# GpSimd's additions put on VectorE, and loads, statistics and roots moved between the stages of a four-layer graph and expert network

## The chip, the cores and the metric

The kernel runs on one core of one Trainium2 chip. The metric is the device time of one execution in microseconds (us), lower being better; each kernel is run several times and the median is taken. Engines: TensorE (PE, and PEld for its weight loads), VectorE (DVE), ScalarE (ACT), GpSimd (POOL), and SyncE (SP), which here only starts DMAs. Matmuls read SBUF and write PSUM.

## The reference

3125 rows of 256 float32 values and 50000 edges (`src`, `dst`, a weight each) go through four layers, each with a layer norm in front and a residual around it:

```
x = x + gnn0(norm(x))    # three static graph sums of 64 columns with relu, plus a dynamic sum
                         # x[dst] * (gelu(x W1 + b1) W2 + b2)[src]; then (static + dynamic | skip) W_aggr + b
x = x + ffn0(norm(x))    # each row to its best of 8 experts (256 -> 1024 -> 256), capacity limited
x = x + gnn1(norm(x))    # two weighted graph convolutions, norm 1/sqrt(deg), batch norm, relu
x = x + ffn1(norm(x))    # each row to its best 2 of 8 experts (256 -> 512 -> 256), gelu
```

`deg` in `gnn1` is the sum of the edge weights that arrive at a row, plus 1; its inverse root (`dinv`) scales both ends of each edge. The graph sums are done as dense matmuls with matrices of counts or weights that the kernel builds from the edges.

## The kernel before, in words

The rows lie in T = 25 tiles of P = 125 rows. The kernel is a row of stages, each with its own buffers and semaphores; between two stages stand a barrier of all engines, a clearing of the semaphores, and a barrier. Within a stage the order of the work on each engine is written out by hand, and every dependency is a semaphore. `move` (line 79) starts two DMAs, for partitions 0 to 111 and the rest. The stages that the change touches:

- **Sorting the edges** (`sort_edges`). J = 18 rounds place the edges: VectorE makes for each round j the one-hot tensors `value` (L401) and `place` (L428) into two buffers, TensorE has 25 matmuls (L331) per round on them. Among the rounds' matmuls TensorE spreads 51 pieces of the small gelu network (`beside`, L284 to L304) in slots of 5 matmuls, from round FROM to round TILL (3 to 16, 70 slots); ScalarE turns their results over (L228, L234, L240, L241), after normalising x (L221). The same 64 columns of x are also split into three bf16 parts: ScalarE copies each part (L224, L232), GpSimd subtracts it from what is left (L199, L202). After the last round VectorE and ScalarE write the slots out (L156).
- **The static sums** (`static_sums`), three times 25 steps; in the first of them GpSimd forms the weights of the dynamic part from `h`, `b2` and `dyn` (L1092, L1094), used at the stage's end.
- **The last sums** (`last_sums`). Step k: 25 matmuls into one of two PSUM buffers (L1269); VectorE's `update` (a reduce L1293 and two operations, L1296, L1299) gives a tile of h. From step FROM = 16 on TensorE follows each step's matmuls with three tiles of an output multiply (transpose L1248, ScalarE's copy L1285, matmul L1254), into a ring of RING = 4 PSUM buffers; `multiply(q)` waits until the addition of tile q - 4 has read its buffer. VectorE adds the results to `xr` (`add`, L1310) in the same step, and first makes `xr` = x + skip for five tiles at a time (`base`, L1305). The bias is put on `skip` by GpSimd (L1239), five operations that wait for the loads of `skip`.
- **The first routing** (`route_first`) begins with `layer_norm`: 25 `bn_stats` (L682), the mean and variance chain, then the normalised rows and the gate.
- **The first experts** (`first_experts`): GpSimd gathers the rows of one expert (L1813), TensorE turns and multiplies them, SP loads the weights of expert e + 2 when e is done with its buffers.
- **The second graph layer** (`second_gnn`): SP loads `later`, the experts' results, in five moves, then strips of the weight matrix (125 x 2000 float32) into a ring of five; GpSimd adds the identity on the diagonal block of each strip (L2017). VectorE makes `dinv` (L2155 to L2162, with ScalarE's root at L660 and a TensorE transpose at L2075), adds `later` to `xr` (L2168), takes statistics (L2171) and makes the messages (L2188). ScalarE first issues ten loads of weights and columns, then stores `dinv` to DRAM, waits for that, loads it back as a row for all partitions (L2031) and takes the root of the variance (L2034). The matmuls (L2132) need a strip with its identity, and the messages of its rows.
- **The second routing** (`route_second`): SP loads gains, gate and the experts' bias table `b2_all` (1 MB) and then 16 weight blocks of 512 KB for the next stage. VectorE and TensorE wait for the first five loads together (`small_in`, 80) before anything else; then `layer_norm` (L682 to L707), the gate and the ranking follow. `b2_all` is used in the next stage.

## Time and profile before

| | us |
|---|---|
| median of 3 runs | 2071.79 (2071.18 to 2074.78) |
| the profiled execution | 2075.83 |
| its span in the trace | 2074.0 |
| busy: PE, DVE, ACT, POOL | 1715.3, 959.1, 514.7, 373.0 |

The profile comes from one execution. Its span is the time from the first to the last instruction, the execution's own time is a little longer, and the runs' median is that of other executions. Times in the trace count from the span's start. A row of the timeline gives the start, the duration, the engine, the line of the kernel and the operation, with output and inputs by name; xN means N instructions in one row, and the brackets hold the engine's idle time before, with what released it. The granted clock is 1.00 at 2.4 GHz and 0.50 at 1.2 GHz.

### The profile page before, as it was taken

How to read it: one execution, taken by the hardware profiler on the slowest of the kernel's cores; microseconds unless marked ns; L12 is line 12 of the kernel's file. 1: busy time of each engine (PE TensorE's matmuls, PEld its weight loads, DVE VectorE, ACT ScalarE, POOL GpSimd, SP SyncE). 2: the span in 40 equal slices, each digit the busy share in tenths (PEclk: the TensorE clock that was granted, in tenths of full speed). 3: DMA queues.
4: the chain of work that ended last, by engine and by line, in shares of the span. 5: the costliest groups of instructions: out<-in, count | busy, mean ns of one | idle time of the engine just before them, and what ended most of it. 6: DMA issues, size and time to landing. Idle time of an engine off the chain costs nothing. (4 is left out here: it accounts for less than half of the span.)

```text
span 2074.0 us, 31185 instructions
## 1 busy us (share of the span) xinstructions
PE 1715.3 (83%) x10397; PEld 1187.6 (57%) x10397; DVE 959.1 (46%) x2147; ACT 514.7 (25%) x1213; POOL 373.0 (18%) x449
## 2 busy tenths in 40 slices
PE   3788999967898658999669999999999523999990
PEld 3678999966898535666434445555444312556660
DVE  8988899966675752544450001010100455333334
ACT  3327888862110021112120000000000111222220
POOL 0102233311002004332100000000000000455550
PEclk7899999988999868999889999999999856999995
DMA  4113444440015132332195534435655070122216
GB/s 81 36 42 118 138 138 136 140 133 6 25 40 128 54 111 82 107 97 81 41 246 152 144 101 109 120 99 158 167 153 135 0 233 21 49 59 57 59 47 186
DMA packets 118920, 208.83 MB, mean 101 GB/s; under 512 B 31776, under 2 KB 94901, under 8 KB 118430
## 3 DMA queue, kind: packets, MB, share of 16 engines
q1 hardware_dynamic: 88501, 177.92, 30.9%
q0 software_dynamic: 25056, 23.92, 4.3%
q10 hardware_dynamic: 5250, 5.54, 1.0%
q8 instruction: 65, 1.06, 0.2%
q14 instruction: 48, 0.39, 0.1%
HBM read 141.46 MB, written 68.19 MB: 101 GB/s over the span
## 5 line engine op out<-in xcount | busy, mean ns | idle before, releaser
L2132 PE MATMUL bank_w<-strips_w,room_w 125*128 125x500 f32 (+1 forms) x700 | 266.0, 541 | 17.8 <-POOL strips_w L2017 15.9
L2132 PE MATMUL bank_w<-strips_w,later_w 125*128 125x500 f32 (+1 forms) x700 | 264.1, 539 | 3.2 <-DVE aggT_w L2195 1.6
L2132 PEld LDWEIGHTS bank_w<-strips_w,room_w 125*128 125x128 f32 x700 | 127.1, 191 | 158.9 <-issue 158.3
L2132 PEld LDWEIGHTS bank_w<-strips_w,later_w 125*128 125x128 f32 x700 | 126.0, 190 | 141.6 <-issue 139.7
L819 DVE TENSOR_TENSOR hot_b<-hot_b,marks 125x1512 bf16<-125x1512 bf16 (+1 forms) x175 | 151.0, 863 | 23.1 <-DVE hot_b L812 0.9
L913 PE MATMUL p_cw<-hot_b 125*125 125x252 bf16 x625 | 151.9, 278 | 7.0 <-ACT counts L864 1.9
L916 PE MATMUL p_cw<-hot_b 125*125 125x126 bf16 x1250 | 150.9, 220 | 0.0
L916 PEld LDWEIGHTS p_cw<-hot_b 125*125 125x125 bf16 x1250 | 145.6, 138 | 0.0
L848 POOL COPY degs_now<-marks 125x16 bf16 (+3 forms) x175 | 89.3, 510 | 272.8 <-PE p_cw L916 194.4
L1875 PE MATMUL p_out_f<-w_first,hid_f 128*125 128x256 f32 x512 | 112.6, 381 | 0.8 <-ACT hid_f L1891 0.8
L2629 ACT ACTIVATE hidT_v<-p_h_v,b_v 128x125 f32<-128x125 f32 x232 | 65.7, 366 | 187.8 <-PE p_h_v L2588 187.7
L1864 PE MATMUL p_hid_f<-xT_f,w_first 128*128 128x500 f32 x256 | 111.4, 594 | 0.9 <-DVE xT_f L1908 0.9
L2017 POOL TENSOR_TENSOR strips_w<-strips_w,ident 125x125 f32<-125x125 f32 x50 | 22.7, 455 | 496.8 <-DMA strips_w<-weights_dram 496.8
L2577 PE MATMUL p_up_v<-w_all,xT_v 128*125 x232 | 111.1, 602 | 0.7 <-DVE xT_v L2642 0.6
L2599 PE MATMUL p_y_v<-w_all,hidT_v 128*125 x464 | 109.9, 379 | 1.8 <-ACT hidT_v L2629 1.8
L812 DVE TENSOR_TENSOR hot_b<-marks,iota 125x1008 bf16<-125x1008 bf16 (+1 forms) x175 | 109.4, 625 | 4.0 <-PE p_cw L916 2.4
L1875 PEld LDWEIGHTS p_out_f<-w_first,hid_f 128*125 128x125 f32 x512 | 95.5, 188 | 16.5 <-ACT hid_f L1891 1.6
L860 ACT CAST countT<-p_t 125x504 bf16<-125x504 f32 (+1 forms) x175 | 96.4, 551 | 6.3 <-PE p_t L904 6.2
L868 ACT COPY h<-p_cw 125x500 f32<-125x500 f32 (+1 forms) x175 | 94.0, 537 | 15.8 <-DMA weights_dram<-h 15.0
L904 PE MATMUL p_t<-hot_b 125*125 125x126 bf16 x625 | 96.7, 249 | 0.0
L2537 POOL DMA_INDIRECT rows_v<-xn_dram,row_at x58 | 73.6, 1269 | 112.0 <-SPq L2525 94.6
L913 PEld LDWEIGHTS p_cw<-hot_b 125*125 125x125 bf16 x625 | 86.6, 139 | 12.2 <-issue 6.7
(433 smaller groups left out, 2726.9 us busy)
## 6 DMA issues: line engine op xcount, KB each, us to landing
strips_w<-weights_dram SPq DMA_DIRECT2D x50, 875.0 KB
strips_w<-weights_dram SPq DMA_DIRECT2D x50, 492.2 KB
weights_dram<-h SPq DMA_DIRECT2D x100, 218.8 KB
w_first<-in_L_ffn_w_dram SPq DMA_DIRECT2D x16, 1024.0 KB
weights_dram<-h SPq DMA_DIRECT2D x75, 164.1 KB
w_all<-in_L_ffn_W_dram SPq DMA_DIRECT2D x16, 512.0 KB
y_u<-results_dram SPq DMA_DIRECT2D x10, 560.0 KB
strips_w<-weights_dram SPq DMA_DIRECT2D x50, 101.6 KB
```

What stands on the lines that cost most here:

```text
L812: V.tensor_tensor(hot[:, r, 0:2 * k * C].rearrange("p (q h z) -> p q h z", q=2 * k, z=2), ids[:, :, None, :].to_broadcast(two), g.iota[:P, ...
L819: V.tensor_tensor(hot[:, r, 2 * k * C:5 * k * C].rearrange("p (a u h z) -> p a u h z", a=3, u=k, z=2), hot[:, r, k * C:2 * k * C].rearrang ...
L860: nc.scalar.copy(turned[:, r, 0:k, :].rearrange("p u e -> p (u e)"), p_t[r][:P, 0:k * C]).then_inc(ev_t, 1)
L868: nc.scalar.copy(strip[:, r, 0:k, :], p_cw[r][:, 0:k, C:C + P]).then_inc(ev_w, 1)
L904: mm = nc.tensor.matmul(p_t[r][:P, u * C:(u + 1) * C], now[:, 1, u, 0:P], now[:, 0, u, :], start=True, stop=True)
L913: nc.tensor.matmul(p_cw[r][:, u, 0:2 * C], source, now[:, 1:3, u, :], start=True, stop=False, skip_group_check=True)
L916: mm = nc.tensor.matmul(p_cw[r][:, u, C:2 * C], source, now[:, f, u, :], start=False, stop=f == 4, skip_group_check=True)
L1864: mm = nc.tensor.matmul(p_hid[n % 3][:, 0:CP], w1[:, k, f, m * 128:(m + 1) * 128], xT[:, k, f, :], start=(f == 0), stop=(f == F - 1))
L1875: mm = nc.tensor.matmul(p_out[n % 2][0:P, 0:D], hid[:, k, m, u * P:(u + 1) * P], w2[:, k, m, :], start=(m == 0), stop=(m == M1 - 1))
L2132: mm = nc.tensor.matmul(bank[2 * c + f][:, 0:k * P], rows[:, s, f * 128:(f + 1) * 128], strips[:, n % RING, lo:lo + k * P], start=(s == 0) ...
L2577: mm = nc.tensor.matmul(p_up[b][0:P, :], xT[:, b, f, :], g.w1_all[:, bass.ds(e, 1), f, :].rearrange("p a o -> p (a o)"), start=(f == 0), s ...
L2599: mm = nc.tensor.matmul(p_y[b][0:P, 0:D], hidT[:, b, m, :], w, start=(m == 0), stop=(m == M2 - 1))
```

## The change

GpSimd keeps no arithmetic in sorting, first static sum and last sums: its two subtracts go to VectorE behind `place` of rounds 6 and 10, its two operations of the first static sum ahead of VectorE's first update, its five additions into VectorE's steps of the last sums (`share`). ScalarE copies the first part of x after the second group of network pieces, the others after the fifth and eighth. The network's pieces span rounds 2 to 17. In the last sums VectorE's step k has `update(k)`, then one `share` or `base`, then the additions of step k - 1, each followed by the statistics of the tile before (`measure`), so that `route_first` takes none. In `first_experts` the chain of `dinv`, its store, the loads of the second layer's weights and columns, and, behind the last expert weights, the first five strips are put; their buffers and semaphores live until `second_gnn` ends, behind which stand one more clearing and barrier. `route_second` waits for the gains before the scaling, for the gate's weights before the gate, and loads `b2_all` behind the experts' weights, on whose semaphore it counts.

```diff
@@ -195,11 +195,6 @@
-                pool.wait_ge(part_ready, 1)
-                G.tensor_tensor(rest[:], x[:, :, 0:C0], g.xparts[:, :, 0, :], ALU.subtract).then_inc(rest_ready, 1)
-                pool.wait_ge(part_ready, 2)
-                pool.wait_ge(rest_ready, 1)
-                G.tensor_tensor(rest[:], rest[:], g.xparts[:, :, 1, :], ALU.subtract).then_inc(rest_ready, 1)
...
@@ -220,16 +215,16 @@
-                act.wait_ge(normal, T)
-                A.copy(g.xparts[:, :, 0, :], x[:, :, 0:C0]).then_inc(part_ready, 1)
...
-                    if q in (2, 4):
-                        act.wait_ge(rest_ready, q // 2)
-                        A.copy(g.xparts[:, :, q // 2, :], rest[:]).then_inc(part_ready, 1)
+                    if q == 1:
+                        A.copy(g.xparts[:, :, 0, :], x[:, :, 0:C0]).then_inc(part_ready, 1)
+                    if q in (4, 7):
+                        act.wait_ge(rest_ready, q // 3)
+                        A.copy(g.xparts[:, :, q // 3, :], rest[:]).then_inc(part_ready, 1)
...
@@ -315,7 +310,7 @@
-                FROM, TILL = 3, J - 1
+                FROM, TILL = 2, J
...
@@ -441,6 +436,13 @@
+                    if j == 6:
+                        dve.wait_ge(part_ready, 1)
+                        V.tensor_tensor(rest[:], x[:, :, 0:C0], g.xparts[:, :, 0, :], ALU.subtract).then_inc(rest_ready, 1)
+                    if j == 10:
+                        dve.wait_ge(part_ready, 2)
+                        dve.wait_ge(rest_ready, 1)
+                        V.tensor_tensor(rest[:], rest[:], g.xparts[:, :, 1, :], ALU.subtract).then_inc(rest_ready, 1)
...
@@ -671,16 +673,19 @@
-               halfway=None):
+               halfway=None, scale_in=None, measured=False):
...
-    with dve.Fori(0, T // FEW) as m:
-        for u in range(FEW):
-            V.bn_stats(one(stats, m * FEW + u), one(x, m * FEW + u)).then_inc(rows_done, 1)
-    dve.wait_ge(rows_done, T)
+    if measured:
+        dve.sem_inc(rows_done, T)
+    else:
+        with dve.Fori(0, T // FEW) as m:
+            for u in range(FEW):
+                V.bn_stats(one(stats, m * FEW + u), one(x, m * FEW + u)).then_inc(rows_done, 1)
+        dve.wait_ge(rows_done, T)
...
@@ -691,6 +696,8 @@
+    if scale_in is not None:
+        dve.wait_ge(scale_in, 32)
...
@@ -1088,11 +1096,6 @@
-                if i == 0:
-                    nc.gpsimd.tensor_tensor(g.h[:], g.h[:], g.b2[:, None, :].to_broadcast([P, T, C0]), ALU.add).then_inc(cleared, 1)
-                    pool.wait_ge(cleared, 1)
-                    nc.gpsimd.tensor_tensor(g.dyn[:], g.dyn[:], g.h[:], ALU.mult).then_inc(cleared, 1)
-                    pool.wait_ge(cleared, 2)
...
@@ -1191,8 +1194,14 @@
+                if i == 0:
+                    V.tensor_tensor(g.h[:], g.h[:], g.b2[:, None, :].to_broadcast([P, T, C0]), ALU.add).then_inc(weighted, 1)
+                    dve.wait_ge(weighted, 1)
+                    V.tensor_tensor(g.dyn[:], g.dyn[:], g.h[:], ALU.mult).then_inc(weighted, 1)
...
+                if i == 0:
+                    dve.wait_ge(weighted, 2)
...
@@ -1230,14 +1239,6 @@
-            @block.gpsimd
-            def _(pool):
-                pool.wait_ge(ba_in, 16)
-                for c in range(NM):
-                    pool.wait_ge(skip_in[c], 32)
-                    nc.gpsimd.tensor_tensor(skip[:, part(c), :], skip[:, part(c), :],
-                                            ba[:, None, :].to_broadcast([P, FEW, D]), ALU.add).then_inc(skipped, 1)
...
@@ -1299,6 +1300,11 @@
+                def share(c):
+                    dve.wait_ge(skip_in[c], 32)
+                    V.tensor_tensor(skip[:, part(c), :], skip[:, part(c), :], ba[:, None, :].to_broadcast([P, FEW, D]),
+                                    ALU.add).then_inc(skipped, 1)
...
@@ -1310,20 +1316,28 @@
+                def measure(q):
+                    dve.wait_ge(out_read, q + 1)
+                    V.bn_stats(g.stats[:, q, :], xr[:, q, :]).then_inc(measured, 1)
+                dve.wait_ge(ba_in, 16)
...
-                    for q in tiles(k):
-                        while bases * FEW <= q:
-                            base(bases)
-                            bases += 1
+                    if k >= FROM - 2 and (k - FROM) % 2 == 0 and bases < NM:
+                        share(bases)
+                    elif k >= FROM - 1 and bases < NM:
+                        base(bases)
+                        bases += 1
+                    for q in tiles(k - 1):
...
-                while bases < NM:
-                    base(bases)
-                    bases += 1
-                for q in range(begun(T - 1), T):
+                        if q > 0:
+                            measure(q - 1)
+                for q in range(begun(T - 2), T):
...
-                dve.wait_ge(out_read, T)
+                    measure(q - 1)
+                measure(T - 1)
+                dve.wait_ge(measured, T)
...
@@ -1687,7 +1702,7 @@
-                layer_norm(nc, dve, step, g.xr, xn, stats, small, rows_done, var_ready, root_done)
+                layer_norm(nc, dve, step, g.xr, xn, stats, small, rows_done, var_ready, root_done, measured=True)
...
@@ -1790,16 +1805,30 @@
+                sp.wait_ge(dinv_read, 1)
+                sp.dma_start(g.dinv.rearrange("(t p) -> t p", p=P), dinv_t[:]).then_inc(dinv_out, 16)
+                for i, name in enumerate((g.L1_gnn_W1, g.L1_gnn_W2)):
+                    sp.dma_start(g.w_gnn[i][:], name.rearrange("(f i) o -> i f o", i=128)).then_inc(g.gnn_in, 16)
+                for i, name in enumerate((g.L1_gnn_b1, g.L1_gnn_b2, g.L1_gnn_gamma, g.L1_gnn_beta)):
+                    for f in range(F):
+                        sp.dma_start(g.cols_gnn[:, i, f:f + 1], name[f * 128:(f + 1) * 128, None]).then_inc(g.gnn_in, 16)
...
+                for s in range(STRIPS):
+                    move(sp, g.strips[:, s, :], g.weights[s * P:(s + 1) * P, 0:16 * P], g.strip_in[s])
+                sp.wait_ge(dinv_out, 16)
...
@@ -1849,8 +1878,11 @@
+                pe.wait_ge(dinv_ready, 1)
+                nc.tensor.transpose(p_out[1][0:T, 0:P], dinv[:], g.ident[0:P, 0:P]).then_inc(dinv_turned, 1)
...
+                pe.wait_ge(dinv_read, 1)
...
@@ -1907,6 +1939,14 @@
+                step(V.tensor_reduce(dinv[:], g.deg[:, :, 0:3], AX.X, ALU.add))
+                step(V.tensor_scalar_add(dinv[:], dinv[:], 1.0))
+                step(V.tensor_scalar(real[:], dinv[:], 0.0, None, ALU.is_gt))
+                V.tensor_scalar_max(dinv[:], dinv[:], 1e-30).then_inc(deg_ready, 1)
+                inverse_root(nc, dve, step, dinv[:], rooted[:], tmp[:], deg_rooted)
+                V.tensor_tensor(dinv[:], dinv[:], real[:], ALU.mult).then_inc(dinv_ready, 1)
+                dve.wait_ge(dinv_turned, 1)
+                V.tensor_copy(dinv_t[:], p_out[1][0:T, 0:P]).then_inc(dinv_read, 1)
...
@@ -1914,6 +1954,8 @@
+                    if e == 0:
+                        dve.wait_ge(ahead_in, 16 * 7)
...
@@ -1957,26 +1999,20 @@
-        strips = sb("strips_w", [P, RING, 16 * P], F32)
+        strips, dinv, w, cols = g.strips, g.dinv_w, g.w_gnn, g.cols_gnn
...
@@ -2002,8 +2038,9 @@
-                        if n >= RING:
-                            sp.wait_ge(strip_used, n - RING + 1)
+                        if n < RING:
+                            continue
+                        sp.wait_ge(strip_used, n - RING + 1)
...
@@ -2019,15 +2056,6 @@
-                for i, name in enumerate((g.L1_gnn_W1, g.L1_gnn_W2)):
-                    act.dma_start(w[i][:], name.rearrange("(f i) o -> i f o", i=128)).then_inc(w_in, 16)
-                for i, name in enumerate((g.L1_gnn_b1, g.L1_gnn_b2, g.L1_gnn_gamma, g.L1_gnn_beta)):
-                    for f in range(F):
-                        act.dma_start(cols[:, i, f:f + 1], name[f * 128:(f + 1) * 128, None]).then_inc(w_in, 16)
-                root(nc, act, dinv[:], rooted[:], deg_ready, deg_rooted)
-                act.wait_ge(dinv_read, 1)
-                act.dma_start(g.dinv.rearrange("(t p) -> t p", p=P), dinv_t[:]).then_inc(dinv_out, 16)
-                act.wait_ge(dinv_out, 16)
...
@@ -2323,13 +2339,14 @@
-                    sp.dma_start(gb[:, k, :], v[None, :].to_broadcast([P, D])).then_inc(small_in, 16)
-                sp.dma_start(wr[:], g.L1_ffn_Wr.rearrange("(f i) e -> i f e", i=128)).then_inc(small_in, 16)
-                sp.dma_start(br[:], g.L1_ffn_br[None, :].to_broadcast([P, NE])).then_inc(small_in, 16)
-                sp.dma_start(g.b2_all[:], g.L1_ffn_b2[None, :, :].to_broadcast([P, NE, D])).then_inc(small_in, 16)
+                    sp.dma_start(gb[:, k, :], v[None, :].to_broadcast([P, D])).then_inc(gamma_in, 16)
+                sp.dma_start(wr[:], g.L1_ffn_Wr.rearrange("(f i) e -> i f e", i=128)).then_inc(wr_in, 16)
+                sp.dma_start(br[:], g.L1_ffn_br[None, :].to_broadcast([P, NE])).then_inc(wr_in, 16)
...
+                for lo, hi in PARTS:
+                    sp.dma_start(g.b2_all[lo:hi], g.L1_ffn_b2[None, :, :].to_broadcast([hi - lo, NE, D])).then_inc(w_all_in, 16)
...
@@ -2374,7 +2391,7 @@
-                pe.wait_ge(small_in, 80)
+                pe.wait_ge(wr_in, 32)
...
@@ -2416,9 +2433,9 @@
-                dve.wait_ge(small_in, 80)
...
-                           halfway)
+                           halfway, scale_in=gamma_in)
+                dve.wait_ge(wr_in, 32)
...
@@ -2715,7 +2732,7 @@
-                pe.wait_ge(w_all_in, NE * 32)
+                pe.wait_ge(w_all_in, NE * 32 + 32)
...
@@ -2757,6 +2774,7 @@
+        g.stats = keep(whole, "stats", [P, T, 6], F32)
...
@@ -2784,17 +2802,25 @@
+        with ExitStack() as graph:
+            g.strips, g.dinv_w = keep(graph, "strips_w", [P, STRIPS, 16 * P], F32), keep(graph, "dinv_w", [P, T], F32)
+            g.w_gnn = [keep(graph, f"w{i}_w", [128, F, D], F32) for i in range(2)]
+            g.cols_gnn = keep(graph, "cols_w", [128, 4, F], F32)
+            g.strip_in = [nc.alloc_semaphore(name=unique(f"strip_in{k}")) for k in range(STRIPS)]
+            g.gnn_in = nc.alloc_semaphore(name=unique("gnn_in"))
+            with ExitStack() as slots:
...
+                route_first(nc, g, ahead_in)
+                first_experts(nc, g, ahead_in)
+                nc.clear_and_free_semaphores([ahead_in])
+                nc.all_engine_barrier()
+            second_gnn(nc, g)
+            nc.clear_and_free_semaphores(g.strip_in + [g.gnn_in])
...
-        second_gnn(nc, g)
...
```

## Rows read from the trace of the kernel before

**Rows 1.** Timeline, sorting: start, duration, engine, line, operation [idle before <- releaser].

```profile
42.95 12.40 ACT L221 ACTIVATE x_in<-x_in,small 125x256 f32<-125x256 f32 x25 [7.89 <-DVE small L436]
...
53.74 2.93 PE L331 MATMUL bank_a<-value_a,place_a 125*125 125x125 bf16 x25 [2.46 <-DVE place_a L428]
...
56.99 3.21 POOL L199 TENSOR_TENSOR left<-x_in,xparts 125x1600 f32<-125x1600 f32 x1 [51.48 <-ACT xparts L224]
...
57.28 4.58 DVE L428 TENSOR_TENSOR place_a<-rank_a,iota 125x3150 bf16<-125x3150 bf16 x1
...
61.91 1.10 PE L284 MATMUL bank_a<-ident,x_in 125*128 125x125 f32 x4 [5.24 <-DVE place_a L428]
...
65.44 1.80 DVE L428 TENSOR_TENSOR place_a<-rank_a,iota 125x3150 bf16<-125x3150 bf16 x1
...
153.66 2.22 PE L331 MATMUL bank_a<-value_a,place_a 125*125 125x125 bf16 x35
...
155.92 5.56 DVE L156 CAST marks<-bank_a 125x200 bf16<-125x200 f32 x20 [0.92 <-PE bank_a L331]
```

**Rows 2.** Windows, sorting: length, busy time by engine, granted clock, DMA share, GB/s.

```profile
61.00:67.00 6.00, 4.87 (x19) 3.89 (x20) 5.93 (x7) 2.33 (x3) 0.00 (x0) 0.50 0.01 1
```

**Rows 3.** Timeline, end of the static messages and first static sum.

```profile
476.42 1.82 DVE L1040 TENSOR_TENSOR own<-own,b_static 125x1600 f32<-125x1600 f32 x1
...
484.76 2.57 DVE L1166 SCALAR_TENSOR_TENSOR summed<-summed,dinv_s,own 125x64 f32<-125x64 f32 x1
...
487.61 0.30 PE L1122 MATMUL p_turn_s<-ident,h_now 125*64 125x125 f32 x1 [1.22 <-DVE h_now L1172]
```

**Rows 4.** Timeline, last sums, VectorE and TensorE.

```profile
669.63 2.28 PE L1269 MATMUL p_agg_l<-xparts,counts 125*125 125x192 bf16 x25 [1.47 <-DVE summed_l L1293]
...
675.32 3.83 PE L1269 MATMUL p_agg_l<-xparts,counts 125*125 125x192 bf16 x25 [0.97 <-DVE summed_l L1293]
...
700.52 2.28 PE L1269 MATMUL p_agg_l<-xparts,counts 125*125 125x192 bf16 x25
...
702.84 0.36 DVE L1293 TENSOR_REDUCE summed_l<-p_agg_l 125x64 f32<-125x192 f32 x1 [1.18 <-PE p_agg_l L1269]
...
704.05 0.42 DVE L1310 TENSOR_TENSOR xr<-xr,p_out_l 125x256 f32<-125x256 f32 x1 [0.28 <-PE p_out_l L1254]
...
704.10 1.12 PE L1254 MATMUL p_out_l<-wa_l,hT_l 64*125 64x256 f32 x4
...
705.16 2.28 PE L1269 MATMUL p_agg_l<-xparts,counts 125*125 125x192 bf16 x25
```

**Rows 5.** Windows, last sums.

```profile
672.00:675.00 3.00, 2.10 (x9) 0.99 (x7) 2.97 (x3) 0.67 (x3) 3.00 (x3) 1.00 0.00 0
```

**Rows 6.** Timeline, start of the first routing.

```profile
715.89 8.27 DVE L682 BATCH_NORM_STATS2 stats_r<-xr  x25 [1.73 <-PEq L63]
```

**Rows 7.** Timeline, start of the first experts, TensorE.

```profile
786.31 1.93 PE L1846 MATMUL p_turn_f<-ident,rows_f 125*128 125x125 f32 x8 [9.64 <-DMA rows_f<-xn_dram,row_at]
```

**Rows 8.** Windows, late in the first experts, and early in the second graph layer.

```profile
961.00:1011.00 50.00, 49.23 (x171) 31.29 (x171) 20.44 (x58) 10.84 (x16) 7.13 (x6) 1.00 0.10 28
1030.00:1036.00 6.00, 0.00 (x0) 0.00 (x0) 0.00 (x0) 1.11 (x1) 0.00 (x0) 0.50 0.96 235
```

**Rows 9.** Timeline, start of the second graph layer.

```profile
1029.04 9.94 SPq L85 DMA_DIRECT2D later_w<-results_dram  x10
...
1038.69 1.47 DVE L2168 TENSOR_TENSOR xr<-xr,later_w 125x1280 f32<-125x1280 f32 x1
...
1046.26 0.19 DVE L666 RECIPROCAL small_w<-small_w 125x5 f32<-125x5 f32 x1 [2.93 <-ACT small_w L2034]
...
1047.59 1.70 DVE L2188 TENSOR_SCALAR room_w<-xr,small_w 125x256 f32<-125x256 f32 x5
...
1054.30 5.99 PE L2132 MATMUL bank_w<-strips_w,room_w 125*128 125x500 f32 x10 [15.85 <-POOL strips_w L2017]
```

**Rows 10.** Timeline, start of the second routing.

```profile
1680.48 1.73 DVE L682 BATCH_NORM_STATS2 stats_z<-xr  x5 [19.90 <-DMA b_all<-in_L_ffn_b_dram]
```

More of the change, by code:

```diff
@@ L1561 @@
 LARGEST = 1e4
+STRIPS = 5
 def route_first(nc, g, ahead_in):
@@ L1792, in first_experts @@
         dve_step, z_ready = sem("dve_step_f"), sem("z_ready_f")
+        rooted, tmp, real = (sb(f"{k}_f", [P, T], F32) for k in ("rooted", "tmp", "real"))
+        dinv, dinv_t = g.dinv_w, sb("dinv_t", [T, P], F32)
+        deg_ready, deg_rooted, dinv_ready, dinv_turned, dinv_read, dinv_out = (
+            sem(k) for k in ("deg_ready", "deg_rooted", "dinv_ready", "dinv_turned", "dinv_read", "dinv_out"))
         with nc.Block() as block:
@@ L1880, in _ @@
             def _(act):
+                root(nc, act, dinv[:], rooted[:], deg_ready, deg_rooted)
                 act.wait_ge(b1_turned, 1)
@@ L1940, in second_gnn @@
 def second_gnn(nc, g):
-    RING = 5
+    RING = STRIPS
     FEW = 5
@@ L2073, in _ @@
             def _(pe):
-                pe.wait_ge(dinv_ready, 1)
-                nc.tensor.transpose(bank[7][0:T, 0:P], dinv[:], g.ident[0:P, 0:P]).then_inc(dinv_turned, 1)
                 def up(c):
```

42 lines of the change are left out of this document (12 added, 30 removed).

## The prediction

> **What bounds the kernel now.** The page's share of busy time comes first: TensorE leads it, but the reader is to see that its busy time is unevenly spread, so that the question in each stage is what TensorE, or in the two routing stages VectorE, waits for last. I then read the timeline of the six stages that the change touches, and the windows for TensorE's clock and the DMA. What to see: in the sorting of the edges VectorE's `place` L428 takes 4.58 beside GpSimd's subtract and 1.80 without it, and TensorE, which has stood idle 5.24, has work until 155.88 from 61.91 on [rows 1]; the clock is still at 1.2 GHz there [rows 2]. In the first static sum one small VectorE operation takes 2.57 and TensorE waits 1.22 [rows 3]. In the last sums TensorE waits 1.47 and 0.97 beside GpSimd's additions, then runs one aggregation at half clock; later each step is TensorE's alone, 4.64 long [rows 4, 5]. The first routing opens with 8.27 of statistics [rows 6]. The experts' first matmuls wait 9.64 for gathered rows [rows 7], and DMA is nearly idle late in that stage [rows 8]. In the second graph layer TensorE first works 25 us after the stage's start [rows 9], and the second routing opens with 19.90 of VectorE waiting for a bias table that is used much later [rows 10].
>
> **The sum's base.** The profiled execution took 2075.83 us (span 2074.0 and 1.83 around it), 4.04 above the median of the runs, 2071.79. I make the sum on the profiled execution and subtract 4.04 at the end.
>
> **Sorting.** Two subtracts leave GpSimd for VectorE, two operations of 125x1600 at 1.82 (L1040) [rows 3]: 3.6 on an engine that afterwards waits for TensorE, so nothing. The network's pieces begin in round 2, whose matmuls ran at 53.74, not in round 3 at 61.91 [rows 1]: 8.17 earlier. ScalarE frees at 42.95 + 12.40 = 55.35, which costs the first copy some 0.4; the first part's copy moves behind the second piece group, where ScalarE has room. There are as many pieces and matmuls as before, and with fewer pieces per slot the 35 matmuls left alone at 153.66 (2.22) mix in with them. VectorE's waits for the parts come after `place` of rounds 6 and 10; both parts are copied by pieces that TensorE has passed two rounds before, so these waits should be empty. SP's last two stores keep their place behind the last piece and end under VectorE's 5.56 of L156 [rows 1]; if that cover failed they would cost at most some 2. Taken: **-8.0**; bounds -9.5 (all 8.17 and the tail) and -5 (the 5.24 of idle time alone).
>
> **First static sum.** Two operations of 1.82 come before the first update, in VectorE's wait for the first aggregation; TensorE's 1.22 goes [rows 3]. **-1.2**; bounds -1.5 and +0.5, the 3.6 being longer than that wait by some tenths if VectorE starts late.
>
> **Last sums.** GpSimd's additions go, and with them 1.47 + 0.97 of waiting and 3.83 - 2.28 = 1.55 of half clock [rows 4]: -4.0. VectorE gets the five additions (as L2168 at 1038.69, 1.47 each [rows 9]), and 25 `bn_stats` at 0.33, from 8.27 for 25 [rows 6]. Its order also changes: in step k it now does the update, then a `share` or a `base`, and only then the three additions out of the PSUM ring, those of step k-1. The ring has four places, so TensorE's multiply of the second of a step's three tiles waits for the first of these additions. Let A be the start of a step's 25 matmuls and R = A + 2.32 the reduce (700.52 to 702.84). The update frees VectorE some 0.9 later (704.05 - 0.28), the share ends at R + 2.37, the first addition (0.42) at R + 2.79; the second, behind one `bn_stats` (0.33), at R + 3.55 = A + 5.87. Before, the second multiply ran at 704.10 = A + 3.58; now A + 5.11, and the third at A + 5.87, so the next step begins at about A + 6.39, where it was 705.16 = A + 4.64 [rows 4]. That is 1.75 in each of the six full steps 17 to 22, 0.3 less in the first: +10.2. The last step's update stands behind three additions and statistics (1.1), and two statistics close the stage (0.4): +1.5. So far +7.7. The clock is the unknown. With TensorE busy 2.10 of 3.00 us it fell to half next [rows 5], and the new gap between aggregations, some 4.1 us, is about half idle. A step at half clock costs 1.55 more; none of six gives +7.7, all give +17. I take two of six, nearest to the one fall that the trace has: **+10.8**; bounds -4 (no ring wait) and +17.
>
> **First routing.** The statistics arrive ready: **-8.3** [rows 6], as everything behind is VectorE's chain. Its loads, and SP's stores behind them, lie later than the first normalised rows, but the stage's end is some 45 us off and covers them.
>
> **First experts.** The roots' chain moves here: four small VectorE operations, ScalarE's root, six more, one TensorE transpose and one copy, about 5 us, and eleven DMAs on SP, all inside TensorE's 9.64 of waiting for rows [rows 7]. GpSimd's gathers share the engines with 0.5 MB of weights: **+0.5**, bounds 0 and +2. Ten strip loads (5 MB) follow the last weights on SP; in 961 to 1011 DMA is 0.10 busy, and at 235 GB/s they take 22 us [rows 8], so they are free unless the last scatter meets them. Nothing stands behind them on SP but the wait for the roots' store, long done.
>
> **Second graph layer.** Now the first strips and the roots are there, and VectorE begins with L2168 when the first part of `later` (625 KB) is in. Issued from 1029.04 on, 1.0 for each DMA, it can't land before 1029.04 + 1.0 + 2.7 at 235 GB/s, 1032.7; before, it was in by 1038.69 [rows 8, 9]. The row of roots (1562 KB) is now asked for at the same moment and takes a share; I take 1036.5, nearer to the late end. From 1038.69 to the end of the first of five messages (1047.59 + 1.70 / 5) are 9.24, of which VectorE's wait behind the roots' store was 2.93, and some 0.45 of that is the root's own way through ScalarE: 6.75 remain. TensorE starts at 1043.3, not 1054.30: **-11.0** [rows 9]; bounds -8.9 and -14.8. GpSimd's identity additions on ready strips end before that. A later strip (977 KB, 4.3 us at 235 GB/s) loads under the matmuls of the one before, ten of which take 5.99 [rows 9], and stays hidden. One more clear and barrier behind the stage: half of the 1.73 that a stage's change costs [rows 6], **+0.8**.
>
> The Trainium skill ("DMA: Bandwidth & Descriptors", section "Issuing engines are not separate DMA queues") says that transfers started by several engines run on the same 16 engines and interleave. By that the upper part of this range holds; by the row of 1030 to 1036, alone, the lower.
>
> **Second routing.** VectorE starts at once: of 19.90 the barrier's 1.73 stays, **-18.2** [rows 10, 6]. It then waits for the gains only before scaling, 11 us in, and they head SP's queue. The bias table (1 MB) goes behind 8 MB of weights; both are wanted only by the next stage, some 55 us on. Bounds -15 (some of that comes back as a wait for the gains) and -19.
>
> **Sum**: -8.0 - 1.2 + 10.8 - 8.3 + 0.5 - 11.0 + 0.8 - 18.2 = -34.6: 2041.2 profiled, 2037.2 as a median.
>
> **Rivals.** *(a) The adds keep ahead of the ring.* If `share` and the additions fit before TensorE needs the place, the last sums give -4.0 in place of +10.8: 2022.4. For it: the fourth place lets one tile run ahead, and the reduce may start sooner than counted. Against: the count above. *(b) The clock falls in every full step.* +17 in place of +10.8: 2043.4. For it [rows 5]; against, the steps at 700.52 and 705.16, with short waits between them, ran at full clock [rows 4]. The Trainium skill ("TensorE: Matmul & The Clock Gate", section "A second HAM failure mode: psum-queue depth-cycling") tells of a kernel in which short idle times between matmul groups, from cycling PSUM buffers, made the clock fall and rise again and again. By that (b) is the case; rows 5 agree for one fall. *(c) The loads come late.* The first part of `later` lands at 1038.69 as before, and the gathers lose 2: 2037.2 + 2.1 + 1.5 = 2040.8. *(d) The sorting doesn't start earlier.* If the pieces of round 2 wait for ScalarE's normalising and only the idle 5.24 less 1.82 goes: 2037.2 + 4.6 = 2041.8. *(e) Slower.* TensorE begins the pieces in round 2 with a clock of 0.50; if the mixed pieces never raised it, each matmul would take 3.83 / 2.28 = 1.7 times as long [rows 4], up to 66 us over the 94 us to the stage's end: about 2103. It decides once it lasts for more than half of that, 50 us. Against: the same mix began cold at 61 [rows 2] and was at full clock for the last 35 matmuls (2.22, 64 ns each) [rows 1].
>
> **How the numbers follow.** Forecast 0.42, (a) 0.20, (b) 0.18, (c) 0.08, (d) 0.08, (e) 0.02, and 0.02 that parts cancel within 0.2% (4.1 us, about what a measurement of this kernel can tell from no change). Faster 0.96, same 0.02, slower 0.02. The range takes in (a) to (d) with the bounds of sorting and the second layer: 2021 to 2050.
>
> **What would show it.** Round 2's pieces at about 54 and TensorE's last sorting matmul near 148; no VectorE operation there above 2; in the last sums, multiplies that wait for `xr` additions (L1310's successor) by 1 to 2 us and steps of some 6.4; no statistics at the first routing's start; the first strip matmul 14 us after its stage's start, not 25; the second routing's statistics within 2 us of the barrier. Wrong it would be if TensorE's steps in the last sums stay at 4.6, if the strips or `later` still arrive last, or if the sorting's last matmul stays beyond 151.

## The result, and the profile after

The changed kernel takes 2048.31 us (median of four runs, 2045.70 to 2052.23) against 2071.48 before (four runs, one more than in the table of before, 2066.78 to 2074.78): the ratio is 0.989, 95% interval 0.9876 to 0.9904. That is 23 us faster. The forecast was 2037.2, some 11 us too low, in a range of 2021 to 2050. The profiled execution took 2045.70 (span 2044.0), at the low end of its runs, and the one of before (2075.83) above its own, so the two traces differ by 30.0 where the medians differ by 23.2. Unchanged stages make up 3.6 of those 30.0, in small parts that differ as much between other runs of the same code; the stages that were touched make 26.4, as the table shows. Each length is taken between the same two events of both traces.

| stretch | before | after | difference | forecast |
|---|---|---|---|---|
| sorting, span's start to its last VectorE operation | 161.55 | 153.56 | -8.0 | -8.0 |
| first static sum, first matmul to that of the second | 76.30 | 74.85 | -1.4 | -1.2 |
| last sums, first matmul to VectorE's last operation | 81.66 | 98.01 | **+16.4** | +10.8 |
| first routing, first VectorE operation to TensorE in the experts | 60.45 | 52.34 | -8.1 | -8.3 |
| first experts, TensorE's first to the load of `later` | 252.70 | 253.75 | +1.1 | +0.5 |
| second layer, load of `later` to the first strip matmul | 25.26 | 16.32 | -8.9 | -11.0 |
| VectorE idle at the second routing's start | 19.90 | 2.64 | -17.3 | -17.4 |

So the parts that were meant to gain did, nearly as counted, and one stage gives back 16.4 us, twice what sorting gains. The page's first line says little of it: TensorE's busy time has even grown, from 1715.3 to 1721.7.

Sorting, by the timeline: the network's first piece runs at 53.95, in round 2, where it was 61.91 [rows 1], and TensorE's last matmuls end at 147.9. VectorE's `place` of the next round, which took 4.58 beside GpSimd's subtract, takes 1.80 [rows 1], and L156 follows TensorE's last matmuls at once.

```profile
53.95 1.10 PE L279 MATMUL bank_a<-ident,x_in 125*128 125x125 f32 x4 [2.46 <-DVE place_a L423]
...
57.48 1.80 DVE L423 TENSOR_TENSOR place_a<-rank_a,iota 125x3150 bf16<-125x3150 bf16 x1
...
147.93 5.55 DVE L156 CAST marks<-bank_a 125x200 bf16<-125x200 f32 x20 [5.30 <-PE bank_a L326]
```

The first static sum: GpSimd's two operations are now two of 1.83 on VectorE, they end 0.21 ahead of the first reduce, the small operation behind it takes 0.28 instead of 2.57 [rows 3], and TensorE's transposition of its result, at 476.46, has no wait in front.

```profile
472.56 1.83 DVE L1200 TENSOR_TENSOR dyn<-dyn,h 125x1600 f32<-125x1600 f32 x1
474.60 0.36 DVE L1166 TENSOR_REDUCE summed<-p_agg 125x64 f32<-125x192 f32 x1 [0.21 <-PE p_agg L1109]
475.00 0.28 DVE L1169 SCALAR_TENSOR_TENSOR summed<-summed,dinv_s,own 125x64 f32<-125x64 f32 x1
```

The last sums, TensorE's and VectorE's rows of the first full steps, and the 25 matmuls of the later ones. The row at 665.11 answers to 704.10 of before, those at 666.85 and 675.22 to 700.52 and 705.16 [rows 4].

```profile
659.98 2.28 PE L1270 MATMUL p_agg_l<-xparts,counts 125*125 125x192 bf16 x25
...
663.15 1.48 DVE L1311 TENSOR_TENSOR xr<-xr,counts 125x1280 f32<-125x1280 f32 x1
...
665.11 1.81 PE L1255 MATMUL p_out_l<-wa_l,hT_l 64*125 64x256 f32 x4 [1.48 <-DVE xr L1316]
...
666.85 4.26 PE L1270 MATMUL p_agg_l<-xparts,counts 125*125 125x192 bf16 x25
...
673.96 1.32 PE L1255 MATMUL p_out_l<-wa_l,hT_l 64*125 64x256 f32 x4 [1.14 <-DVE xr L1316]
...
675.22 3.93 PE L1270 MATMUL p_agg_l<-xparts,counts 125*125 125x192 bf16 x25
...
683.77 4.26 PE L1270 MATMUL p_agg_l<-xparts,counts 125*125 125x192 bf16 x25
...
692.13 3.80 PE L1270 MATMUL p_agg_l<-xparts,counts 125*125 125x192 bf16 x25
...
700.53 3.40 PE L1270 MATMUL p_agg_l<-xparts,counts 125*125 125x192 bf16 x25
...
708.04 2.28 PE L1270 MATMUL p_agg_l<-xparts,counts 125*125 125x192 bf16 x25
```

The second multiply of each step waits 1.1 to 1.5 for an addition that has the `base` or `share` (1.48) ahead of it, and the 25 matmuls behind that wait take 3.4 to 4.3 us instead of 2.28 in five of six cases. Steps that were 4.64 long are 8.0 on the mean (659.98 to 708.04 for six). Two windows of the first of them show the clock that TensorE was granted (the third number from the right): full, then half.

```profile
660.00:662.00 2.00, 2.00 (x25) 2.00 (x25) 0.37 (x1) 0.00 (x0) 0.00 (x0) 1.00 0.00 0
...
666.00:668.00 2.00, 2.00 (x10) 1.35 (x9) 0.29 (x1) 0.00 (x0) 0.00 (x0) 0.50 0.03 8
```

The remaining rows, in order: the first routing begins with what used to follow the statistics [rows 6]; in the experts the roots' transpose (775.91) lies inside TensorE's wait for the first rows, which come 10.96 after the stage's first matmul (9.97 before, 9.64 of it the wait of [rows 7]); in the second layer the addition waits for `later`, and TensorE for the messages, no longer for strips [rows 9]; the second routing's statistics start at once [rows 10].

```profile
719.98 0.20 DVE L691 TENSOR_TENSOR small_r<-stats 125x25 f32<-125x25 f32 x1 [1.50 <-PEq L63]
```

```profile
772.32 0.33 PE L1880 MATMUL p_hid_f<-ident,b_rows 64*128 64x64 f32 x1 [2.77 <-PEq L63]
775.91 0.41 PE L1882 MATMUL p_out_f<-ident,dinv_w 125*25 125x125 f32 x1 [3.26 <-DVE dinv_w L1947]
783.28 1.93 PE L1875 MATMUL p_turn_f<-ident,rows_f 125*128 125x125 f32 x8 [6.96 <-DMA rows_f<-xn_dram,row_at]
```

```profile
1026.07 11.54 SPq L85 DMA_DIRECT2D later_w<-results_dram  x10
...
1035.58 1.49 DVE L2184 TENSOR_TENSOR xr<-xr,later_w 125x1280 f32<-125x1280 f32 x1 [17.00 <-DMA later_w<-results_dram]
...
1042.39 15.85 PE L2157 MATMUL bank_w<-strips_w,room_w 125*128 125x500 f32 x31 [27.24 <-DVE room_w L2204]
```

```profile
1652.38 8.26 DVE L687 BATCH_NORM_STATS2 stats_z<-xr  x25 [2.64 <-PEq L2823]
```

### The profile page after: what moved, and what is told of

Same layout as the page of the kernel before. It is cut to its first block and busy times, and to the rows that moved or that the text cites. A ratio compares the mean times of both kernels' runs of the same rounds, so it can differ in the third digit from the quotient of the medians.

```text
span 2044.0 us, 31143 instructions
## 1 busy us (share of the span) xinstructions
PE 1721.7 (84%) x10397; PEld 1192.1 (58%) x10397; DVE 950.8 (47%) x2156; ACT 514.5 (25%) x1213; POOL 347.2 (17%) x440
## 5 line engine op out<-in xcount | busy, mean ns | idle before, releaser
L2616 PEld LDWEIGHTS p_y_v<-w_all,hidT_v 128*125 128x125 f32 x464 | 82.4, 187 | 12.6 <-issue 2.6
```

The source lines that it names most:

```text
L2616: mm = nc.tensor.matmul(p_y[b][0:P, 0:D], hidT[:, b, m, :], w, start=(m == 0), stop=(m == M2 - 1))
```

## The experiments

Each is the changed kernel with one edit. The theory on the lost 16.4 us, called "ring and clock": the additions that were put one step late make TensorE wait for a place in its PSUM ring, and these waits let its clock fall. The rival: VectorE is simply full, with 25 statistics and five shares more. "The stage" is from the first matmul to VectorE's last operation: 98.0 in the changed kernel, 81.7 before.

**e1_same_step: the additions back in their own step.** The statistics and shares stay on VectorE.

```diff
+                    if k == T - 3:
+                        base(bases)
+                        bases += 1
-                    for q in tiles(k - 1):
+                    for q in tiles(k):
...
-                for q in range(begun(T - 2), T):
+                for q in range(begun(T - 1), T):
```

> Last sums only: the additions of step k stand in step k again, behind its share or base; the last base moves one step ahead. Theory 'ring and clock' (the delayed additions make TensorE wait for a place in the PSUM ring, and those waits let the clock fall): no wait of TensorE for xr additions above 0.5 us, steps of about 4.6 us, the granted clock at 1.00 between 663 and 706, the stage (first matmul to last addition) near 78 us instead of the 98 of the changed kernel, the whole about 2048 - 20 = 2028 us. Rival 'VectorE is full' (shares, additions and 25 statistics are simply more than a step holds): the stage gains less than 5 us, and TensorE waits for VectorE's reduce instead, by about 1 us a step.

Measured: 2030.57 us (2029.11 to 2037.53, four runs), ratio 0.9797 to before (0.9774 to 0.982), and a stage of 77.4. In the timeline the second multiply runs without a wait, and the steps are 4.64 long.

```profile
666.31 2.28 PE L1270 MATMUL p_agg_l<-xparts,counts 125*125 125x192 bf16 x25
...
669.89 1.12 PE L1255 MATMUL p_out_l<-wa_l,hT_l 64*125 64x256 f32 x4
670.94 2.28 PE L1270 MATMUL p_agg_l<-xparts,counts 125*125 125x192 bf16 x25
```

The ring's wait is the cause of the loss, and VectorE isn't full: it does all that the change gave it, statistics too, in a stage 4.3 shorter than before. With this one edit the change would have been worth some 44 us in place of 23.

**e2_adds_first: still one step late, but ahead of the share.**

```diff
+                    if k == T - 2:
+                        base(bases)
+                        bases += 1
+                    for q in tiles(k - 1):
+                        add(q)
+                        if q > 0:
+                            measure(q - 1)
                     if k >= FROM - 2 and (k - FROM) % 2 == 0 and bases < NM:
                         share(bases)
...
-                    for q in tiles(k - 1):
-                        add(q)
-                        if q > 0:
-                            measure(q - 1)
```

> Last sums only: the additions stay one step late, but stand ahead of the share or base within the step. Theory 'ring and clock': the first addition ends 1.4 us earlier, TensorE's wait falls from 1.5 to at most 0.3 us, the clock stays at 1.00, the stage takes 79 to 81 us, the whole about 2030 us. Rival 'VectorE is full': about as the changed kernel, 2045 us or more. A third, that any additions one step late cost a full ring wait, would show waits of 0.7 us or more for the third tile.

Measured: 2029.41 us in one run, a stage of 79.8. The pair of multiplies takes 1.32, not 1.12, and begins some 0.15 later in the step; the 25 matmuls stay at 2.28.

```profile
670.38 1.32 PE L1255 MATMUL p_out_l<-wa_l,hT_l 64*125 64x256 f32 x4
...
671.63 2.28 PE L1270 MATMUL p_agg_l<-xparts,counts 125*125 125x192 bf16 x25
```

So being a step late costs 0.33 a step (666.66 to 671.63 is 4.97, against 4.64); what cost the rest is the 1.48 of `share` or `base` between the update and the first addition.

**e3_fill_the_wait: matmuls that keep TensorE busy while it waits.** Their results are overwritten by the next step.

```diff
...
                         if q > first:
+                            if k is not None and q == last - 1 and q >= first + 2 and k > FROM:
+                                pe.wait_ge(agg_read, k)
+                                for s in range(14):
+                                    nc.tensor.matmul(p_agg[(k + 1) % 2][0:P, 0:3 * C0], counts_of(g, k)[:, s, :],
+                                                     now[:, s, :, :].rearrange("p k c -> p (k c)"), start=True, stop=True)
                             multiply(q - 1)
...
```

> The changed kernel with 14 more matmuls on TensorE in each full step of the last sums, where it waits for the ring's place (into the accumulation buffer that the next step starts anew, so nothing of the result changes). If the idle time itself lets the clock fall, TensorE now shows 1.00 throughout, the 25 matmuls of a step take 2.28 us in place of 3.4 to 4.3, the steps 6.4 to 6.8 us in place of 8.2, and the stage takes 88 to 91 us instead of 98: extra work, less time. If the clock falls for another reason, or the wait alone makes the loss, the stage stays at 98 or grows by up to 8.

Measured: 2036.48 us in one run, a stage of 88.0. With 84 matmuls more the kernel is some 10 us faster. The timeline shows a step, and the windows of the same stretch of this kernel and of the changed one the clock.

```profile
664.37 1.32 PE L1266 MATMUL p_agg_l<-xparts,counts 125*125 125x192 bf16 x14
...
667.04 2.28 PE L1275 MATMUL p_agg_l<-xparts,counts 125*125 125x192 bf16 x25
...
673.42 2.28 PE L1275 MATMUL p_agg_l<-xparts,counts 125*125 125x192 bf16 x25
```

```profile
660.00:706.00 46.00, 41.88 (x349) 31.62 (x349) 31.09 (x72) 4.76 (x22) 0.00 (x0) 1.00 0.00 1
```

```profile
660.00:706.00 46.00, 37.56 (x201) 28.11 (x200) 23.25 (x54) 4.14 (x18) 0.00 (x0) 0.74 0.00 1
```

The multiplies are as late as in the changed kernel, the wait is only filled, and yet the granted clock is 1.00 in place of 0.74, and a step takes 6.38 (667.04 to 673.42) in place of 8.0. This splits the 20.6 between the changed kernel and e1: 10.0 are the clock, 10.6 the wait.

**e4_row_later: the row of roots asked for after ScalarE's first root.**

```diff
-                act.dma_start(dinv_row[:], g.dinv[None, :].to_broadcast([128, N])).then_inc(row_in, 16)
                 for n, (lo, hi) in enumerate(BATCHES):
                     act.wait_ge(var_ready, n + 1)
                     A.activation(small[:, 3, lo:hi], small[:, 1, lo:hi], ACT.Sqrt).then_inc(root_done, 1)
+                    if n == 0:
+                        act.dma_start(dinv_row[:], g.dinv[None, :].to_broadcast([128, N])).then_inc(row_in, 16)
```

> Second graph layer only: ScalarE asks for the row of roots (1562 KB) after its first root, not at the stage's start. If that transfer shares the engines with the first part of the experts' results, the first addition of those (35.58 - 26.07 = 9.5 us after the stage's first DMA issue) comes 2 to 4 us earlier, at 5.5 to 7.5 us, and the first strip matmul with it. If the results' own loads set it, or their latency, it stays within 0.5 us of 9.5. The row itself is used some 100 us later, so nothing else moves.

The start of the stage:

```profile
1031.47 7.18 SPq L85 DMA_DIRECT2D later_w<-results_dram  x10
...
1036.69 1.49 DVE L2185 TENSOR_TENSOR xr<-xr,later_w 125x1280 f32<-125x1280 f32 x1 [12.70 <-DMA later_w<-results_dram]
...
1043.50 2.87 PE L2158 MATMUL bank_w<-strips_w,room_w 125*128 125x500 f32 x3 [22.94 <-DVE room_w L2205]
```

The addition begins 5.2 after the first issue (1036.69 - 1031.47), not 9.5, and the first strip matmul 12.0 after it, not 16.3. The row does take time from `later`, and costs 4.3 up to the first strip matmul. Half of that is lost again within the stage: from the first issue to the second routing's statistics it is 624.1, and 626.3 in the changed kernel, so 2.2 are left. The largest part of the loss, 1.7, is one group of 24 matmuls behind a wait of 1.99 that both kernels have; whether the edit brings that about isn't shown. The granted clock of the 20 us around it is 0.91 here (1203 to 1223) and 1.00 in the changed kernel (1202 to 1222). First the group in this run, then in the changed kernel:

```profile
1216.37 9.52 PE L2158 MATMUL bank_w<-strips_w,room_w 125*128 125x500 f32 x24 [1.99 <-DVE aggT_w L2212]
```

```profile
1214.90 7.83 PE L2157 MATMUL bank_w<-strips_w,room_w 125*128 125x500 f32 x24 [1.99 <-DVE aggT_w L2211]
```

Measured: 2050.68 us in one run. It was 5.4 later than the changed kernel's profile already at this stage's start, 3.5 of it in the last sums and the first routing, which are the same code: here all six aggregations behind a ring wait run slowly, and the last sums take 101.4.

**e5_pieces_from_3 and e6_pool_subtracts: the two halves of the sorting.** First the pieces in rounds 3 to 16, with the subtracts on VectorE; then pieces from round 2, with the subtracts on GpSimd.

```diff
-                FROM, TILL = 2, J
+                FROM, TILL = 3, J - 1
```

> Sorting only: the changed kernel with the network's pieces in rounds 3 to 16 again, the subtracts still on VectorE. If the 8.0 us of sorting come from the earlier start of the pieces, the last sorting matmul goes from 148 to about 152 to 153: the 3.3 us that GpSimd cost VectorE stay won, about 4.5 us are lost. If they come from the engines' contention alone, it stays within 1 us of 148. If VectorE's own subtracts cost TensorE something, a wait of TensorE for place shows at rounds 7 and 11.

```diff
+                pool.wait_ge(part_ready, 1)
+                G.tensor_tensor(rest[:], x[:, :, 0:C0], g.xparts[:, :, 0, :], ALU.subtract).then_inc(rest_ready, 1)
+                pool.wait_ge(part_ready, 2)
+                pool.wait_ge(rest_ready, 1)
+                G.tensor_tensor(rest[:], rest[:], g.xparts[:, :, 1, :], ALU.subtract).then_inc(rest_ready, 1)
...
-                    if j == 6:
...
-                    if j == 10:
...
```

> Sorting only: the changed kernel with the two subtracts on GpSimd again, pieces from round 2. If contention costs the stage time whatever the pieces' start, VectorE shows operations stretched by 2.5 to 3 us beside each subtract, but now later (after the second and fifth piece group), when TensorE is the bound and VectorE has slack: the last matmul stays within 1 us of 148. If the slack isn't enough, it is 2 to 6 us later.

Rows of e5, then of e6:

```profile
59.90 1.10 PE L279 MATMUL bank_a<-ident,x_in 125*128 125x125 f32 x4 [3.46 <-DVE place_a L423]
...
154.28 5.55 DVE L156 CAST marks<-bank_a 125x200 bf16<-125x200 f32 x20 [0.92 <-PE bank_a L326]
```

```profile
76.44 0.80 PE L300 MATMUL bank_a<-low_a,xT_a 128*125 128x320 f32 x2 [1.90 <-DVE place_a L428]
...
90.75 4.75 DVE L428 TENSOR_TENSOR place_a<-rank_a,iota 125x3150 bf16<-125x3150 bf16 x1
...
150.66 5.55 DVE L156 CAST marks<-bank_a 125x200 bf16<-125x200 f32 x20 [5.30 <-PE bank_a L331]
```

L156, which starts when the last round's matmuls end, comes at 154.28 and 150.66, against 147.93 in the changed kernel and 155.92 before. So the start in round 2 brings 6.4, rather than the 4.5 expected, and GpSimd's subtracts cost 2.7 even in rounds in which VectorE has slack: two operations are stretched to 3.52 and 4.75 (0.49 and 1.80 without them), and TensorE waits 1.90 for `place` once. That was expected only as the second case. Measured: 2055.12 and 2055.74 us, one run each, in which the last sums, the same code, also took 0.4 and 2.5 more than in the changed kernel's profile.

**e7_strips_late: the layer loads its first strips itself; the roots are made early.**

```diff
-                for s in range(STRIPS):
-                    move(sp, g.strips[:, s, :], g.weights[s * P:(s + 1) * P, 0:16 * P], g.strip_in[s])
...
-                        if n < RING:
-                            continue
-                        sp.wait_ge(strip_used, n - RING + 1)
+                        if n >= RING:
+                            sp.wait_ge(strip_used, n - RING + 1)
```

> Second graph layer only: the first five strips are loaded by the layer itself, behind the experts' results, the roots still made early. If the strips were the wait that ended last, the first strip matmul comes 23 to 26 us after the stage's first DMA issue, as before the change (25.3), not 16.3. If the chain of the roots was the wait, it comes at 16 to 18 us, and the early strips bought nothing.

The start of the stage:

```profile
1030.22 11.85 SPq L85 DMA_DIRECT2D later_w<-results_dram  x10
...
1046.52 1.70 DVE L2201 TENSOR_SCALAR room_w<-xr,small_w 125x256 f32<-125x256 f32 x5
...
1055.93 0.45 POOL L2051 TENSOR_TENSOR strips_w<-strips_w,ident 125x125 f32<-125x125 f32 x1 [31.71 <-DMA strips_w<-weights_dram]
...
1056.53 4.50 PE L2154 MATMUL bank_w<-strips_w,room_w 125*128 125x500 f32 x5 [37.23 <-POOL strips_w L2051]
```

The first strip matmul comes 26.3 after the first issue, 1.0 later than before the change: the messages are there from 1046.52 on, the strip's identity ends at 1056.4. The strips were the wait that ended last, and the early roots alone bring nothing. Measured: 2063.27 us in one run.

**e8_pool_shares: e1 with the bias additions on GpSimd.**

```diff
...
+                pool.wait_ge(ba_in, 16)
+                for c in range(NM):
+                    pool.wait_ge(skip_in[c], 32)
+                    nc.gpsimd.tensor_tensor(skip[:, part(c), :], skip[:, part(c), :],
+                                            ba[:, None, :].to_broadcast([P, FEW, D]), ALU.add).then_inc(skipped, 1)
...
-                def share(c):
...
-                        share(bases)
+                        pass
...
```

> Last sums only: run e1 (additions in their own step, statistics in the stage) with the five bias additions on GpSimd again. If GpSimd's additions beside VectorE cost what the kernel before lost, VectorE's small operations are stretched to 2 to 3 us between 655 and 670, TensorE waits once or twice by about 1 to 1.5 us, the clock falls once, and the stage takes 80.5 to 83 us in place of e1's 77. If they cost nothing, the stage takes at most 77.5, since VectorE then has 7 us less to do.

The rows around GpSimd's five additions:

```profile
656.80 14.26 POOL L1248 TENSOR_TENSOR counts<-counts,ba_l 125x1280 f32<-125x1280 f32 x5 [102.91 <-DMA counts<-skip_dram]
...
657.69 2.09 DVE L1305 SCALAR_TENSOR_TENSOR summed_l<-summed_l,dinv_s,own 125x64 f32<-125x64 f32 x1
659.81 2.81 DVE L1308 SCALAR_TENSOR_TENSOR h<-summed_l,dyn 125x64 f32<-125x64 f32 x1
...
662.94 2.28 PE L1278 MATMUL p_agg_l<-xparts,counts 125*125 125x192 bf16 x25 [1.56 <-DVE summed_l L1302]
...
674.14 1.43 PE L1263 MATMUL p_out_l<-wa_l,hT_l 64*125 64x256 f32 x4 [1.85 <-DVE xr L1320]
...
675.50 3.57 PE L1278 MATMUL p_agg_l<-xparts,counts 125*125 125x192 bf16 x25
```

Measured: 2038.1 us (2036.79 to 2039.54, four runs), 7.5 more than e1 by the medians, though the two ratios to the kernel before (0.9817, 0.9801 to 0.9834, against e1's 0.9797) differ by 4 us only and their intervals overlap. The stage is clearer: 83.8, 6.4 more than e1 and a little over the range. While GpSimd's five additions run (14.26), VectorE's operations of 0.28 and 0.23 take 2.1 to 2.8, TensorE waits 1.56, 0.99 and 1.85, and one aggregation runs at half clock.

**e9_table_first: the second routing waits for the bias table.**

```diff
+                dve.wait_ge(gamma_in, 64)
                 layer_norm(nc, dve, step, g.xr, xn, stats, small, rows_done, var_ready, root_done, gb[:, 0, :], gb[:, 1, :],
-                           halfway, scale_in=gamma_in)
+                           halfway)
...
+                for lo, hi in PARTS:
+                    sp.dma_start(g.b2_all[lo:hi], g.L1_ffn_b2[None, :, :].to_broadcast([hi - lo, NE, D])).then_inc(gamma_in, 16)
                 for e in range(NE):
...
```

> Second routing only: the bias table is loaded ahead of the experts' weights again, and VectorE waits for it and the gains before its statistics. If the wait for the table was the whole cost, VectorE's statistics begin 17 to 18 us later after the last operation of the layer before (20 us, not 2.6), and the kernel takes 2046 + 17 = 2063 us in the same conditions. If the stage has other slack behind (loads of weights that end later), part of it comes back by the stage's end: less than 15.

The statistics' start:

```profile
1666.58 8.27 DVE L687 BATCH_NORM_STATS2 stats_z<-xr  x25 [16.04 <-DMA b_all<-in_L_ffn_b_dram]
```

Measured: 2062.09 us in one run, and 16.04 of idle time, 13.4 more than in the changed kernel rather than 17 to 18. Nothing of it comes back. The table in two DMAs, of 112 and 13 partitions, came some 4 us earlier than in one of 125 [rows 10]. The Trainium skill ("DMA: Bandwidth & Descriptors", section "Why a DMA increments its semaphore by 16 and not by 1") says that a DMA is spread over the largest number of engines up to 16 that divides the outermost size of both its sides; by that rule it would be 5 for 125 partitions and 16 for 112. The direction agrees; the two forms weren't tried alone.

**e10_both: e1 and e4 together.**

> The changed kernel with two edits: the additions of step k in step k (e1) and the row of roots asked for after ScalarE's first root (e4). If the two gains stand side by side, as they lie in different stages, e1's 2030.6 us less the 4.3 of e4's first part: about 2026 us, 2.1 to 2.4% below the kernel before. If the later row only moves the transfer onto the strips' loads, or the clock's phase eats it, 2029 to 2032.

The second layer's start:

```profile
1007.77 7.58 SPq L85 DMA_DIRECT2D later_w<-results_dram  x10
...
1019.88 2.87 PE L2161 MATMUL bank_w<-strips_w,room_w 125*128 125x500 f32 x3 [23.02 <-DVE room_w L2208]
```

Measured: 2027.62 us (2025.61 to 2029.42, five runs), ratio 0.9765 (0.9747 to 0.9784). The first strip matmul comes 12.1 after the first issue and the last sums take 77.5, so both gains show. As in e4, the second doesn't last: from the first issue to the second routing's statistics it is 624.2, and 626.5 in e1, so 2.2 of the 4.3 are left (the group behind the wait of 1.99 takes 9.52 here and 7.83 in e1). This is the fastest version, 47 us under the kernel before by the medians of its comparison (2074.75), about twice the change itself; against e1 the two intervals overlap.

## Why the prediction was right or wrong

**The sign and the terms of four stages came out as argued.** Sorting (-8.0 for -8.0), the first static sum (-1.4 for -1.2), the first routing (-8.1 for -8.3) and the second routing (-17.3 for -17.4, the barrier's 0.8 included) are the prices of the rows of before. The sorting was taken back in halves (e5, e6) and the bias table alone (e9); no run takes back the first static sum or the first routing. e5 and e6 show that the -8.0 was made of the earlier start and of GpSimd's absence: 6.4 for the earlier pieces, 2.7 for GpSimd (with the pieces late, as in e5, GpSimd's part is 155.92 - 154.28 = 1.6, so the two don't simply add).

**The step that failed: "I take two of six" in the last sums.** The count of the ring's wait was right: 1.75 a step was forecast, steps of 6.39, and with the clock held by extra matmuls (e3) they are 6.38. Without the clock the stage grew by 6.3 (88.0 in e3 against 81.7), where 7.7 had been counted. What was mis-sized is the clock: 3.1 were put down for it (two slow steps at 1.55), and it cost 10.0 (five, at 2.0 on the mean). The forecast let it fall in two steps of six because the trace of before had one fall; in the changed kernel it fell in five of the six steps that follow a ring wait (aggregations of 4.26, 3.93, 4.26, 3.80 and 3.40; only the last is 2.28 long). The rows of before held a hint: their one fall came behind waits of 1.47 and 0.97 in two steps running [rows 4], and the new steps wait by 1.07 to 1.48, each of them. Why one of six keeps the clock isn't shown: the last one waits 1.48 too. In five other runs with this stage unedited (e4 to e7 and e9) it takes 98.2 to 101.4, with five or six slow aggregations. This was rival (b), with +17 in the stage; +16.4 was measured. Its total, 2043.4, was nearer to the 2048.3 measured than the forecast. The Trainium skill ("TensorE: Matmul & The Clock Gate", section "A second HAM failure mode: psum-queue depth-cycling") tells of a kernel in which PSUM buffers are cycled in each iteration and the short idle times between groups of matmuls make the clock fall and rise again and again. This case's trace agrees: 0.74 granted on the mean from 660 to 706, and 1.00 once the wait is filled.

**Half failed: the second layer.** The range held (-8.9 at its edge), the value didn't. `later` came 9.5 after the first issue, not 7.5: the row of roots on ScalarE's queue took more from it than assumed, 4.3 by e4. The Trainium skill's rule ("DMA: Bandwidth & Descriptors", section "Issuing engines are not separate DMA queues") gave the late end of the range, and e4 agrees with it: 9.5 with both transfers at once, 5.2 without the row. The rest of the count, 6.75 from the addition to the first matmul, came out at 6.81 (1035.58 to 1042.39).

**First experts.** +1.1 instead of +0.5: the gathered rows come 1.0 later (783.28 - 772.32 = 10.96 against 9.97 [rows 7]), and the five strips cost nothing, as forecast: from there to the stage's end both kernels take 242.7 to 242.8. Whether the weights that SP loads meanwhile make the 1.0 wasn't tried alone.

**What the rest is.** The touched stretches sum to -26.4 where -34.6 was forecast; 5.6 of these 8.2 are the last sums. The remaining 3 us between sum and medians are within what the runs of one kernel differ by. That the total held is partly luck: 2048.3 lies 1.7 inside the range's upper end, and one of its four runs (2052.23) above it.

**Rivals (a), (c), (d), (e).** (a), additions that keep ahead of the ring, didn't happen; in e1 they do, and (a)'s time, 2022.4, is 8 below e1's. (c) came about in its first part: `later` was added 9.5 after its first issue, where (c) had 9.65; the gathers lost 1.0 and not 2. (d) didn't happen. (e): the clock rose at about 61 under the mixed pieces, as it had before between 67 and 68; nothing stayed slow.

## What to carry to other kernels

When an operation is moved onto the engine that frees another engine's ring buffer, put it behind the freeing operation and not ahead of it: 1.5 us there cost 1.75 a step by waiting, and as much again by the clock. Price a wait on TensorE with the clock that follows it, from a row where such a wait occurred, and take every step that repeats the wait, not a share of them. GpSimd operations beside VectorE were dear even where VectorE had slack; what is taken off them is a gain only as long as the order on VectorE is kept. Read a gain at the end of its stage and not at the first matmul: of e4's 4.3 us, 2.2 were left there.

## What the runs showed of the hardware that was not expected

- TensorE was faster with more work: 84 matmuls whose results nobody reads made the stage 10.0 us shorter, by holding the clock at 1.00 through waits of 1.5 us.
- A broadcast of 1562 KB, started on another queue at the same moment as ten loads of 3.1 MB, delayed the first 625 KB of these by 4.3 us: they were added 9.5 after the first issue, and 5.2 without the broadcast (e4).
- While GpSimd ran a 125x1280 addition, VectorE operations of 0.23 to 0.28 us took 2.1 to 2.8; that is up to about the length of one GpSimd operation (2.85).
- The same wait doesn't always lower TensorE's clock: behind 1.99 of idle time in the second layer, 24 matmuls took 7.83 in nine of the twelve traces, and 9.52 or 9.53 in e4, e7 and e10. What decides it isn't shown.
